# Reciprocal roots stored as sixteen bytes per partition, read back through a strided product, with every engine's steps in a new order

## The chip, the cores and the metric

One core of a Trainium2 chip runs the program once per call. The metric is device time in microseconds (us) of that core. Five engines work side by side, each on its own list of instructions in order: TensorE (PE, with its weight loads shown as PEld), VectorE (DVE), ScalarE (ACT), GpSimd (POOL) and SyncE (SP), which here does nothing but issue DMAs.

## The reference, cut to what matters

```
x  = x + tanh(g_xattn) * xattn(layernorm(x), ctx, ctx, Wq, Wk, Wv, Wo, bo, g)
x  = x + tanh(g_ffn)   * ffn(layernorm(x), w_gate, w_up, w_down)

xattn:  q, k, v projections over 128 channels, 8 heads of 64
        q = softmax over the head's 64 * scale;  k = softmax over the 1024 columns
        context = k v^T;  out = Wo (context^T q) + bo           # 128 x 1024 per batch
        norm = max(sqrt(sum over the 128 channels of out^2), 1e-12)
        out / norm * g * sqrt(128)
ffn:    ternary weights (sign after scaling by the mean absolute value, 2752 hidden)
        (x @ gate.T) * (x @ up.T) @ down.T
```

x and ctx have 16 batches of 128 channels x 1024 columns. The line that matters here is the norm: each of the 1024 columns of a batch has one reciprocal root, which must multiply all 128 channels, and channels lie on partitions.

## The kernel before, in words

The 16 batches go through the attention one after another, and in pairs (eight groups g) through the feed-forward part. A batch is handled in two halves `hf` of 512 columns from the output projection on. Groups 0 and 1 multiply gate and up directly (`gu`); groups 2 to 7 use stored sums of weight tiles (`store_form`, `load_form`, `product`, `evict`, `pair_mul`, `pair_hi`, `pair_lo`), and each group ends with `down`. The weights are summed, loaded again and quantised in the first 200 us (`wload`, `wsum`, `wquant`, `wsign`).

The path of one half, step by step:

- `outp` (PE) makes 128 x 512 outputs in PSUM; `yev` (ACT) writes them as `y` and their squares as `sq`, the two halves of the tile `ysq`.
- `ss` (PE, L1018): four products of a 128 x 128 piece of `sq` with a column of ones, so that the sum of column k*128+p lands at partition p, place k of a 128 x 4 piece.
- `ssg` (DVE, L1635) guards it; `rs` (POOL, L1819) takes the power -1/2 into `rsv`.
- `put_r` (SP, L793) stores the 128 x 4 values in the DRAM row `r_dram`, in the order of the columns: value k of partition p goes to place k*128+p, so each of the 512 values is a piece of 4 bytes on its own.
- `get_r` (SP, L798) waits until that store has landed (`r_stored`) and reads the row of 2 KB back to all 128 partitions, into `sq`.
- `x2m` (DVE, L1642) waits for it and computes y = sq * coefficient * y. `x2a` (POOL, L1826) adds it to the residual in `xb`, which frees `y` and `sq` for the next half's `yev`. After both halves follow the second layernorm (`ln2`, `rstd2`, `z`), its turn by DMA (`turn_z`, `turn_zs`) and the feed-forward part.

Other DMAs on SP's list stand between these: `turn_k` (L741), `turn_q` (L747) and `turn_c` (L734) turn the 16-bit halves of k, q and ctx by DMA transposes into `kT`, `eT` and `cT`, which PE's three-part products (L838 to L840) read; `load_form` (L789) fetches a 256 KB tile for one `product` (PE, L1078) into a ring of eight; `st_x2`, `reload` and `st_out` move rows. ACT issues the loads of x and ctx. `csum` (PE, L855) makes a range for the next batch's ctx.

The order is written out by hand: `WHEN` gives each step of each kind a number, `in_order` sorts all 3,724 steps by it, and `program` gives each engine its own steps in that order. An engine that stands at a wait issues nothing of what is behind it in its list.

Of the kernel before, what the change touches and what calls it, by code (L numbers as in the profile page):

```python
# [13 lines left out]
P = 128  # L14
# [95 lines left out]
    "kexp": [31, 32, 101, 106, 180, 210, 229, 230, 282, 378, 445, 446, 484, 630, 654, 686, 753, 779, 918, 950, 1067,  # L110
        1068, 1116, 1154, 1175, 1304, 1305, 1359, 1392, 1474, 1499, 1500, 1741, 1742, 1789, 1790, 1925, 1933, 1934,
        1996, 2135, 2199, 2217, 2246, 2350, 2374, 2375, 2404, 2546, 2614, 2650, 2677, 2813, 2814, 2819, 2842, 2974,
        3030, 3071, 3072, 3211, 3245, 3246, 3293],
    "ktr": [71, 87, 100, 117, 191, 209, 249, 258],
    "k_f": [58, 86, 111, 119, 181, 204, 247, 263],
    "kf_hi": [387, 416, 450, 477, 540, 662, 690, 758, 798, 909, 960, 980, 1077, 1098, 1121, 1226, 1270, 1321, 1340,
        1410, 1445, 1490, 1544, 1588, 1744, 1786, 1822, 1845, 1927, 1946, 2003, 2004, 2160, 2206, 2247, 2264, 2365,
        2386, 2437, 2474, 2554, 2620, 2667, 2687, 2815, 2816, 2841, 2860, 2990, 3041, 3088, 3118, 3223, 3247, 3248,
        3294],
    "kf_lo": [366, 415, 467, 486, 568, 658, 721, 749, 797, 915, 964, 981, 1070, 1095, 1159, 1237, 1276, 1332, 1358,  # L120
        1401, 1441, 1507, 1548, 1607, 1763, 1788, 1825, 1848, 1957, 1982, 2016, 2046, 2169, 2221, 2236, 2256, 2384,
        2410, 2434, 2471, 2571, 2623, 2675, 2695, 2789, 2792, 2849, 2895, 2983, 3039, 3086, 3102, 3230, 3240, 3262,
        3279],
    "turn_k": [376, 423, 478, 520, 611, 663, 756, 770, 869, 959, 979, 996, 1087, 1126, 1207, 1225, 1291, 1292, 1365,
        1442, 1460, 1511, 1552, 1585, 1766, 1782, 1835, 1838, 1941, 1966, 2006, 2044, 2168, 2198, 2257, 2270, 2387,
        2391, 2433, 2472, 2590, 2605, 2648, 2681, 2793, 2826, 2844, 2913, 3003, 3077, 3089, 3111, 3227, 3260, 3261,
        3310],
    "ctxk": [91, 153, 215, 276, 449, 588, 726, 845, 943, 1010, 1200, 1251, 1350, 1433, 1559, 1646, 1826, 1889, 2017,
        2083, 2228, 2294, 2432, 2505, 2657, 2719, 2854, 2921, 3104, 3138, 3265, 3336],
# [1785 lines left out]
```

## Time and profile before

| | us |
|---|---|
| median of 2 runs | 1638.73 (1635.12 and 1642.34) |
| profiled execution, its own time | 1629.88 |
| span of that execution, first to last instruction | 1628.1 |

The span and the rows below are of the profiled execution. Times are counted from its first instruction. The "chain" is the work that ended last, followed back from the last instruction, at each step to what released it or to what its engine did before. A DMA piece of the chain lasts from its issue to its landing. "SPq" is the issuing of a DMA on SP. "Idle before" an instruction, in square brackets, names what ended it.

### The profile page before, as it was taken

Reading aid. Unit: us, or ns where it says so; the run is one execution under the profiler, and the core shown is the slowest. Engines: PE = TensorE matmul, PEld = TensorE weight load, DVE = VectorE, ACT = ScalarE, POOL = GpSimd, SP = SyncE. Lnnn points to the kernel's source line nnn. Section 1 sums busy time; section 2 is a strip of 40 time slices with the busy share of each in tenths; the row PEclk is TensorE's granted clock in tenths of the full one; section 3 lists DMA queues with packets and bytes.
Section 4 is the critical chain, followed back from the end, with each engine's and each line's share of the span. In section 5 each row is a group of like instructions: output and inputs, shape, how many; then the busy total and the mean of one; then the engine's idle time right before and its main releaser. Section 6 shows DMA issues by size and latency. Waiting matters only on the chain.

```text
span 1628.1 us, 29984 instructions
## 1 busy us (share of the span) xinstructions
PE 1370.1 (84%) x12280; PEld 974.6 (60%) x12280; DVE 960.6 (59%) x1343; ACT 626.4 (38%) x879; POOL 573.4 (35%) x357
## 2 busy tenths in 40 slices
PE   5766497788979788888899897988799888888999
PEld 3543275554667447864387645965378645774894
DVE  6945575574778574676568563756558573532231
ACT  3865675652424323342234332433334343230120
POOL 0347634554254362333234351324134331322020
PEclk8997699899999899999999999989999999989999
DMA  9956999894755699784975875786777778643531
GB/s 357 333 150 211 217 339 230 186 176 110 129 111 137 97 214 213 157 175 85 181 152 145 143 172 99 220 174 109 127 188 178 106 148 138 169 111 89 151 126 39
DMA packets 422919, 268.43 MB, mean 165 GB/s; under 512 B 342720, under 2 KB 359488, under 8 KB 422784
## 3 DMA queue, kind: packets, MB, share of 16 engines
q1 hardware_dynamic: 415872, 241.36, 67.1%
q10 hardware_dynamic: 6912, 25.17, 4.7%
q8 instruction: 97, 1.59, 0.4%
q14 instruction: 38, 0.31, 0.1%
HBM read 160.76 MB, written 26.02 MB: 115 GB/s over the span
## 4 chain that ended last, share of the span: by engine, by line
PE 34%; DMA 26%; issue 13%; DVE 10%; POOL 8%; SPq 6%; ACT 2%; ACTq 0%; POOLq 0%; DVEq 0%
PE ps L1078 11%; PE ps L1127 11%; DMA r_dram<-rsv 8%; DMA kT<-k 7%; DMA eT<-p 4%; PE ps L838 3%; PE ps L839 3%; PE ps L840 3%; DMA ysq<-r_dram 3%; PE ps L1043 2%; POOL rsv L1819 2%; SPq L747 1%; POOL w_dn L1783 1%; POOL qs L1813 1%; DMA xb<-in_x 1%
## 5 line engine op out<-in xcount | busy, mean ns | idle before, releaser
L1127 PE MATMUL ps<-w_dn,inter_buf 128*128 128x512 fp8e4 x1376 | 312.9, 385 | 7.9 <-DVE fin L1756 4.5
L1127 PEld LDWEIGHTS ps<-w_dn,inter_buf 128*128 128x128 f16 x1376 | 135.9, 100 | 171.3 <-issue 10.1
L1043 PE MATMUL ps<-zT,w_gu 128*128 128x256 f16 x1664 | 195.1, 278 | 24.2 <-DVE gate L1738 20.5
L1078 PE MATMUL ps<-w_gu 128*128 128x128 f16 x2880 | 181.5, 223 | 26.2 <-DVE w_gu L1724 13.2
L1813 POOL TENSOR_TENSOR qs<-qs,q_stat 128x1024 f32<-128x1024 f32 x64 | 132.5, 2072 | 198.7 <-DVE q_stat L1624 198.5
L1043 PEld LDWEIGHTS ps<-zT,w_gu 128*128 128x128 fp8e4 x1664 | 165.5, 100 | 54.0 <-DVE gate L1738 22.4
L1078 PEld LDWEIGHTS ps<-w_gu 128*128 128x128 fp8e4 x2880 | 172.0, 101 | 31.5 <-issue 20.6
L1826 POOL TENSOR_TENSOR xb<-xb,ysq 128x512 f32<-128x512 f32 x32 | 47.6, 1488 | 311.1 <-DVE ysq L1642 292.8
L1869 POOL TENSOR_TENSOR w_gu<-w_gu 128x512 f32<-128x512 f32 x60 | 81.5, 1362 | 164.4 <-DVE w_gu L1724 113.4
L1078 PE MATMUL ps<-zT,w_gu 128*128 128x128 f16 x2176 | 134.1, 220 | 2.6 <-DMA w_gu<-forms 2.6
L1642 DVE SCALAR_TENSOR_TENSOR ysq<-ysq,small 128x512 f32<-128x512 f32 x32 | 23.9, 748 | 185.7 <-DMA ysq<-r_dram 185.7
L1078 PEld LDWEIGHTS ps<-zT,w_gu 128*128 128x128 fp8e4 x2176 | 126.7, 99 | 4.6 <-DMA w_gu<-forms 2.8
L1724 DVE SCALAR_TENSOR_TENSOR w_gu<-ps,w_gu 128x512 f32<-128x512 f32 x120 | 81.5, 686 | 74.9 <-PE ps L1078 71.1
L1139 ACT ACTIVATE k<-ek 128x1024 f16<-128x1024 f32 x56 | 58.9, 1052 | 167.9 <-DMA kT<-k 167.8
L838 PE MATMUL ps<-kT,cT 128*128 128x256 f16 x224 | 68.2, 304 | 55.2 <-DMA kT<-k 51.7
L1139 ACT ACTIVATE w_gu<-ps 128x512 f32<-128x512 f32 x90 | 52.7, 592 | 151.4 <-PE ps L1078 145.2
L1139 ACT ACTIVATE p<-qs 128x1024 f16<-128x1024 f32 x56 | 58.9, 1052 | 130.1 <-DMA eT<-p 92.8
L1381 DVE TENSOR_TENSOR k<-ek,k 128x1024 f16<-128x1024 f32 x56 | 75.0, 1340 | 51.6 <-ACT k L1139 51.6
L1819 POOL TENSOR_TENSOR rsv<-ssv,cst 128x4 f32<-128x4 f32 x32 | 44.7, 1396 | 156.0 <-DVE ssv L1635 156.0
L1384 DVE SCALAR_TENSOR_TENSOR p<-qs,p 128x1024 f16<-128x1024 f32 x56 | 75.2, 1344 | 30.1 <-ACT p L1139 29.9
L1622 DVE TENSOR_REDUCE q_stat<-qs 128x16 f32<-128x1024 f32 x64 | 77.5, 1210 | 18.9 <-ACT qs L1284 18.8
L1246 ACT ACTIVATE ek<-ps,kbias,k_unit 128x1024 f32<-128x1024 f32 x56 | 67.0, 1198 | 54.2 <-DVE kbias L1532 47.4
(193 smaller groups left out, 2627.3 us busy)
## 6 DMA issues: line engine op xcount, KB each, us to landing
w_gu<-forms SPq DMA_DIRECT2D x158, 256.0 KB, 3.9
ct_raw<-forms SPq DMA_DIRECT2D x52, 256.0 KB, 4.6
w_dn<-in_down_w SPq DMA_DIRECT2D x19, 512.0 KB, 7.7
xb<-in_x ACTq DMA_DIRECT2D x16, 512.0 KB, 6.8
ysq<-r_dram SPq DMA_DIRECT2D x32, 256.0 KB, 4.6
x_dram<-xb SPq DMA_DIRECT2D x16, 512.0 KB, 4.6
fin<-x_dram SPq DMA_DIRECT2D x32, 256.0 KB, 3.7
out<-fin SPq DMA_DIRECT2D x32, 256.0 KB, 3.9
```

The source lines that it names most:

```text
L838: nc.tensor.matmul(out_ap, a_h, b_h, start=start, stop=False)
L1043: last = nc.tensor.matmul(ps[:, rest_bank(g, j), s * T:s * T + T], w_gu[:, w, k, :], zT[:, h, k, :], start=(k == 0 and h == 0), stop=(k == ...
L1078: last = nc.tensor.matmul(o, form[:, c, k, :], moving(q, h, k), start=(fresh and c == 0 and k == 0 and h == 0), stop=(k == 3 and h == 1), ...
L1127: mm = nc.tensor.matmul(ps[:, down_bank(g, k), :], inter_of(g, j, u % 2, b), w_dn[:, j, hf * 512:hf * 512 + 512], start=(u == 0), stop=(u ...
L1139: return nc.scalar.activation(out_ap, in_ap, ACT.Copy, scale=scale)
L1381: return nc.vector.tensor_tensor(out_ap, a, b_ap, ALU.subtract)
L1384: return nc.vector.scalar_tensor_tensor(out=out_ap, in0=a, scalar=by, in1=b_ap, op0=ALU.mult, op1=ALU.subtract)
L1622: nc.vector.tensor_reduce(q_stat[:, u % 2, 1, :], q_tile(u), AX_X, ALU.add).then_inc(q_sum, 1)
L1724: nc.vector.scalar_tensor_tensor(out=out, in0=ps[:, slot_bank(g, s, q), :], scalar=B_SCALE, in1=add, op0=ALU.mult, op1=ALU.add).then_inc(e ...
L1813: nc.gpsimd.tensor_tensor(v, v, q_stat[:, u % 2, 1, :].unsqueeze(2).broadcast_to([P, 2 * HEADS, DH]), ALU.mult).then_inc(q_prob, 1)
L1819: nc.gpsimd.tensor_tensor(rsv[:, hf, :], ssv[:, hf, :], neg_half.broadcast_to([P, 4]), ALU.pow).then_inc(rs_ready, 1)
L1869: nc.gpsimd.tensor_tensor(v[:, :, 0, :], v[:, :, 0, :], v[:, :, 1, :], ALU.mult).then_inc(pair_muled, 1)
```

## The change

`put_r` stores the four values of a partition side by side, one piece of 16 bytes per partition, so that the row in DRAM is in the order p*4+k. `get_r` is not changed. `x2m` reads `sq` with a step of four elements (16 bytes) inside and one outside, so that value p*4+k meets column k*128+p of `y`. All numbers of `WHEN` are new; the steps themselves, their waits, buffers and the staging slots are the same.

```
 WHEN = {
...
-    "put_r": [164, 248, 349, 411, 673, 778, 935, 989, 1091, 1155, 1333, 1388, 1556, 1629, 1765, 1805, 1920, 1975,
-        2137, 2253, 2355, 2418, 2601, 2642, 2794, 2835, 3031, 3093, 3184, 3281, 3379, 3455],
-    "get_r": [196, 303, 374, 421, 692, 794, 972, 991, 1125, 1163, 1353, 1425, 1577, 1640, 1773, 1821, 1958, 1990,
-        2163, 2262, 2372, 2427, 2607, 2666, 2807, 2836, 3075, 3103, 3221, 3297, 3421, 3481],
...
+    "put_r": [178, 268, 362, 433, 671, 782, 900, 987, 1092, 1121, 1349, 1402, 1549, 1665, 1772, 1807, 1912, 1975,
+        2154, 2254, 2355, 2427, 2582, 2627, 2789, 2828, 3010, 3086, 3198, 3301, 3411, 3476],
+    "get_r": [250, 299, 376, 443, 686, 789, 963, 1023, 1097, 1126, 1357, 1407, 1587, 1686, 1779, 1836, 1949, 1981,
+        2157, 2262, 2364, 2438, 2599, 2643, 2804, 2830, 3014, 3113, 3265, 3318, 3438, 3479],
 }
...
             def put_r(i, hf):
                 wait(sp, rs_ready, 2 * i + hf + 1)
-                sp.dma_start(r_dram[2 * i + hf, :].rearrange("(k p) -> p k", p=P),
-                             rsv[:, hf, :], allow_slow_non_contiguous=True).then_inc(r_stored, 16)
+                sp.dma_start(r_dram[2 * i + hf, :].rearrange("(p k) -> p k", p=P), rsv[:, hf, :]).then_inc(r_stored, 16)
...
-                nc.vector.scalar_tensor_tensor(out=y, in0=sq, scalar=small[:, COEF_X:COEF_X + 1],
-                                               in1=y, op0=ALU.mult, op1=ALU.mult).then_inc(y_scaled, 1)
+                v = y.rearrange("c (k p) -> c k p", k=4)
+                nc.vector.scalar_tensor_tensor(out=v, in0=sq.rearrange("c (p k) -> c k p", k=4),
+                                               scalar=small[:, COEF_X:COEF_X + 1],
+                                               in1=v, op0=ALU.mult, op1=ALU.mult).then_inc(y_scaled, 1)
```

Counted from the two lists: of SP's 662 steps 157 stand at the same place in both orders, of PE's 897 444, of ACT's 788 165, of DVE's 1,029 183, of POOL's 351 117. Between a `put_r` and its `get_r` SP issues 69 other steps in all before and 51 after. Between `ssg` and its `x2m` DVE has 248 other steps before and 287 after. After the last `ss` PE's list is five products, 24 parts of `down`, three `gu`, 35 products and 24 parts of `down` before, and the same with two products in place of the first five after.

## Rows read from the trace of the kernel before

**Rows 1.** Three stretches of the span: us, busy us (x instructions), PE clock, DMA share, GB/s

```profile
core 0: us, PE busy (x) PEld busy (x) DVE busy (x) ACT busy (x) POOL busy (x), PEclk, DMA share, GB/s
0.00:200.00 200.00, 123.62 (x465) 73.26 (x466) 129.61 (x183) 119.62 (x159) 86.49 (x71) 0.80 0.82 253
200.00:1482.00 1282.00, 1103.74 (x10305) 800.24 (x10303) 793.27 (x1107) 485.70 (x685) 465.86 (x270) 0.94 0.75 158
1482.00:1628.10 146.10, 142.77 (x1516) 101.11 (x1513) 37.76 (x54) 21.05 (x36) 21.04 (x17) 1.00 0.36 105
```

**Rows 2.** The chain that ended last, shares of the span by line

```profile
by line: issue 13.2%; PE ps L1078 11.5%; PE ps L1127 11.0%; DMA r_dram<-rsv 7.7%; DMA kT<-k 7.3%; DMA eT<-p 4.4%; PE ps L838 2.7%; PE ps L839 2.6%; PE ps L840 2.6%; DMA ysq<-r_dram 2.5%; PE ps L1043 2.3%; POOL rsv L1819 1.7%; SPq L747 1.5%;
```

**Rows 3.** The chain in order of time (start, us): stores of the roots, and the end

```profile
170.71 11.31 DMA r_dram<-rsv
...
1104.42 8.23 DMA r_dram<-rsv
...
1377.67 10.78 DMA r_dram<-rsv
...
1482.36 37.52 PE ps L1127 x172
...
1525.12 62.53 PE ps L1078 x1120
```

**Rows 4.** Timeline of SP's queue in one such trip (start, us)

```profile
734.25 0.37 SPq L793 DMA_DIRECT2D r_dram<-rsv  x1
744.45 0.32 SPq L798 DMA_DIRECT2D ysq<-r_dram  x1
744.86 2.96 SPq L741 DMA_TRANSPOSE kT<-k  x1
```

**Rows 5.** Timeline of DVE in the same trip

```profile
732.12 1.22 DVE L1381 TENSOR_TENSOR k<-ek,k 128x1024 f16<-128x1024 f32 x1
...
747.73 0.75 DVE L1642 SCALAR_TENSOR_TENSOR ysq<-ysq,small 128x512 f32<-128x512 f32 x1 [8.28 <-DMA ysq<-r_dram]
```

**Rows 6.** Timeline of PE in the same trip

```profile
749.76 0.56 PE L855 MATMUL ps<-cmx,cst 128*128 128x1 f32 x2 [5.53 <-DVE qs L1616]
```

**Rows 7.** Waits of SP's queue: us in total, times, longest

```profile
SPq L798 <- DMA r_dram<-rsv: 179.7, 24, 10.0
...
SPq L741 <- DVE k L1381: 64.8, 19, 11.5
SPq L747 <- DVE p L1384: 52.0, 16, 10.3
```

**Rows 8.** Waits of the other engines: us in total, times, longest

```profile
DVE ysq L1642 <- DMA ysq<-r_dram: 185.7, 24, 12.9
```

**Rows 9.** Chain pieces of transfers issued right behind a store of the roots

```profile
790.85 11.06 DMA kT<-k
...
1466.87 11.84 DMA ct_raw<-forms
```

**Rows 10.** What the DMA engines moved from 1466.0 to 1479.0 us, in 40 slices

```profile
GB/s 0 0 0 0 5 1 101 113 88 0 0 0 0 0 6 107 82 13 19 13 38 38 32 44 25 32 19 38 19 19 13 32 32 25 25 101 208 366 403 403
```

**Rows 11.** DMA issues: out<-in, count, KB each, median us from issue to landing

```profile
w_gu<-forms SPq DMA_DIRECT2D x158, 256.0 KB, 3.9
ct_raw<-forms SPq DMA_DIRECT2D x52, 256.0 KB, 4.6
...
xb<-in_x ACTq DMA_DIRECT2D x16, 512.0 KB, 6.8
...
forms<-w_gu SPq DMA_DIRECT2D x60, 128.0 KB, 2.1
...
kT<-k SPq DMA_TRANSPOSE x56, 5.2
eT<-p SPq DMA_TRANSPOSE x56, 6.0
...
cT<-c SPq DMA_TRANSPOSE x14, 4.9
```

**Rows 12.** The costliest groups: shapes, count, busy us, mean ns, idle before and releaser

```profile
L1826 POOL TENSOR_TENSOR xb<-xb,ysq 128x512 f32<-128x512 f32 x32 | 47.6, 1488 | 311.1 <-DVE ysq L1642 292.8
...
L1642 DVE SCALAR_TENSOR_TENSOR ysq<-ysq,small 128x512 f32<-128x512 f32 x32 | 23.9, 748 | 185.7 <-DMA ysq<-r_dram 185.7
```

More of the change, by code:

```diff
@@ L110 @@
[L110 to L129, printed above, removed]
@@ L245 @@
-    "form": [357, 1112, 1113, 1119, 1171, 1172, 1191, 1234, 1279, 1288, 1289, 1290, 1339, 1343, 1344, 1390, 1440,
-        1462, 1477, 1478],
-    "load_form": [1517, 1518, 1519, 1533, 1534, 1535, 1538, 1547, 1557, 1558, 1574, 1575, 1576, 1579, 1580, 1581,
[11 rows of a table removed]
-    "product": [1568, 1569, 1596, 1597, 1598, 1613, 1614, 1615, 1621, 1631, 1632, 1642, 1647, 1652, 1663, 1664,
[11 rows of a table removed]
-    "evict": [1582, 1583, 1589, 1599, 1600, 1601, 1602, 1603, 1618, 1619, 1635, 1643, 1644, 1645, 1655, 1656, 1689,
[11 rows of a table removed]
-    "pair_mul": [1593, 1594, 1626, 1700, 1713, 1714, 1724, 1745, 1810, 1811, 2041, 2042, 2063, 2068, 2109, 2233,
[3 rows of a table removed]
@@ new lines @@
+    "cscale": [36, 69, 172, 307, 670, 996, 1072, 1323, 1684, 1880, 2072, 2290, 2508, 2743, 2933, 3120],
+    "c_hi": [212, 358, 685, 1061, 1081, 1315, 1685, 1875, 2043, 2310, 2525, 2759, 2917, 3183],
+    "c_lo": [209, 396, 681, 1045, 1090, 1348, 1712, 1901, 2079, 2321, 2534, 2761, 2936, 3178],
+    "ld_ctxT": [11, 202],
+    "turn_c": [319, 610, 824, 1117, 1266, 1510, 1763, 1968, 2151, 2346, 2504, 2811, 2895, 3268],
[4 rows of a table added]
+    "kmax": [6, 9, 103, 105, 163, 185, 186, 216, 283, 326, 437, 438, 496, 645, 652, 680, 745, 760, 857, 915, 1063,
+        1064, 1086, 1135, 1136, 1261, 1281, 1351, 1358, 1481, 1489, 1536, 1734, 1735, 1789, 1790, 1924, 1948, 1951,
+        1985, 2085, 2139, 2216, 2217, 2353, 2354, 2396, 2397, 2549, 2595, 2662, 2663, 2783, 2784, 2798, 2803, 2945,
+        3003, 3071, 3072, 3210, 3215, 3237, 3238],
@@ new lines @@
+    "kexp": [33, 34, 106, 107, 173, 217, 224, 237, 279, 385, 426, 456, 473, 646, 647, 695, 764, 772, 880, 955, 1067,
+        1068, 1099, 1159, 1163, 1290, 1303, 1339, 1341, 1452, 1474, 1509, 1740, 1751, 1799, 1800, 1920, 1954, 1955,
+        1979, 2120, 2177, 2220, 2221, 2360, 2384, 2385, 2409, 2542, 2607, 2670, 2671, 2813, 2814, 2820, 2822, 2956,
+        3032, 3074, 3075, 3212, 3214, 3253, 3254],
+    "ktr": [53, 97, 112, 126, 182, 208, 226, 260],
+    "k_f": [67, 93, 116, 123, 171, 201, 241, 269],
@@ new lines @@
+    "kf_hi": [397, 413, 430, 465, 549, 668, 702, 758, 826, 918, 961, 979, 1077, 1100, 1137, 1198, 1262, 1312, 1334,
+        1384, 1427, 1455, 1482, 1579, 1743, 1776, 1801, 1815, 1940, 1956, 2001, 2009, 2163, 2195, 2227, 2251, 2362,
+        2404, 2431, 2468, 2561, 2617, 2680, 2692, 2817, 2818, 2846, 2875, 2970, 3050, 3084, 3093, 3242, 3244, 3255,
+        3274],
+    "kf_lo": [387, 418, 457, 521, 562, 673, 697, 765, 829, 901, 950, 985, 1073, 1095, 1160, 1218, 1275, 1332, 1367,
+        1428, 1463, 1511, 1541, 1611, 1741, 1783, 1806, 1832, 1941, 1989, 2016, 2032, 2158, 2214, 2228, 2250, 2365,
+        2401, 2441, 2455, 2579, 2652, 2679, 2694, 2787, 2788, 2861, 2890, 3019, 3060, 3092, 3119, 3222, 3233, 3252,
+        3277],
@@ new lines @@
+    "turn_k": [386, 434, 476, 524, 591, 666, 767, 788, 807, 873, 972, 1005, 1089, 1104, 1182, 1247, 1254, 1299,
+        1383, 1422, 1443, 1505, 1547, 1590, 1742, 1787, 1805, 1837, 1963, 1966, 2006, 2035, 2121, 2244, 2245, 2289,
+        2350, 2383, 2426, 2461, 2539, 2612, 2634, 2654, 2790, 2805, 2847, 2879, 3024, 3077, 3088, 3114, 3211, 3276,
+        3282, 3299],
+    "ctxk": [104, 159, 213, 290, 453, 515, 724, 848, 968, 1017, 1204, 1284, 1379, 1467, 1563, 1628, 1829, 1867,
+        2036, 2067, 2256, 2299, 2423, 2499, 2667, 2703, 2891, 2923, 3106, 3145, 3262, 3319],
@@ new lines @@
+    "krec": [138, 251, 495, 725, 927, 1151, 1362, 1589, 1818, 2087, 2293, 2502, 2723, 2866, 3112, 3279],
+    "cc_hi": [156, 289, 569, 851, 1021, 1267, 1447, 1634, 1872, 2073, 2281, 2503, 2722, 2918, 3148, 3334],
+    "cc_lo": [144, 288, 571, 845, 1004, 1283, 1483, 1631, 1864, 2083, 2284, 2520, 2732, 2938, 3151, 3330],
+    "mprod": [170, 303, 554, 870, 1027, 1306, 1486, 1645, 1893, 2077, 2339, 2519, 2726, 2940, 3177, 3333],
+    "mev": [162, 300, 595, 868, 1029, 1300, 1485, 1640, 1873, 2110, 2311, 2529, 2737, 2941, 3163, 3341],
@@ new lines @@
+    "mabs": [600, 869, 1030, 1307, 1487, 1655, 1883, 2115, 2312, 2537, 2744, 2944, 3168, 3362],
+    "msum": [579, 893, 1034, 1331, 1500, 1675, 1923, 2129, 2352, 2568, 2760, 2998, 3184, 3361],
+    "mscale": [71, 249, 607, 888, 1047, 1316, 1520, 1707, 1922, 2124, 2314, 2577, 2746, 2968, 3172, 3369],
+    "m_hi": [627, 912, 1062, 1311, 1470, 1711, 1902, 2130, 2306, 2564, 2734, 3006, 3174, 3347],
+    "m_lo": [612, 896, 1057, 1322, 1526, 1717, 1925, 2131, 2320, 2584, 2751, 2997, 3173, 3385],
+    "ld_xq": [8, 158, 392, 576, 862, 1039, 1225, 1435, 1738, 1950, 2138, 2274, 2553, 2710, 2990],
[3 rows of a table added]
@@ new lines @@
+    "q_hi": [373, 537, 840, 990, 1197, 1394, 1667, 1905, 2128, 2253, 2538, 2681, 2949, 3245],
+    "q_lo": [352, 582, 821, 982, 1211, 1448, 1714, 1907, 2062, 2282, 2535, 2707, 2969, 3259],
[4 rows of a table added]
+    "qmax": [79, 80, 124, 125, 233, 234, 296, 318, 391, 408, 522, 525, 584, 698, 785, 809, 892, 939, 940, 994, 1003,
+        1088, 1178, 1184, 1239, 1393, 1421, 1438, 1548, 1582, 1583, 1668, 1746, 1830, 1831, 1882, 1978, 2019, 2020,
+        2116, 2152, 2186, 2271, 2272, 2412, 2449, 2450, 2563, 2598, 2646, 2673, 2708, 2816, 2851, 2852, 2950, 3034,
+        3035, 3095, 3096, 3270, 3284, 3312, 3392],
@@ new lines @@
+    "qsub": [81, 82, 127, 129, 252, 253, 297, 324, 427, 428, 528, 542, 597, 719, 803, 850, 902, 941, 959, 997, 1018,
+        1118, 1202, 1214, 1257, 1419, 1423, 1449, 1555, 1598, 1613, 1698, 1765, 1833, 1834, 1911, 1992, 2039, 2070,
+        2118, 2153, 2213, 2275, 2277, 2413, 2451, 2452, 2570, 2626, 2655, 2691, 2728, 2834, 2889, 2896, 2953, 3051,
+        3053, 3107, 3133, 3273, 3311, 3326, 3397],
+    "qexp": [75, 90, 160, 161, 272, 273, 338, 382, 420, 421, 527, 602, 687, 717, 823, 877, 954, 962, 967, 1036,
[3 rows of a table added]
@@ new lines @@
+    "qsum": [98, 110, 168, 184, 280, 281, 367, 368, 429, 446, 547, 651, 694, 774, 814, 863, 924, 970, 971, 1011,
[3 rows of a table added]
+    "qnorm": [49, 50, 51, 52, 284, 286, 361, 407, 451, 572, 585, 586, 705, 775, 876, 886, 945, 966, 981, 1006, 1007,
+        1127, 1241, 1242, 1309, 1416, 1417, 1550, 1551, 1647, 1703, 1715, 1768, 1896, 1897, 1947, 1994, 2031, 2050,
+        2143, 2162, 2222, 2322, 2326, 2351, 2399, 2400, 2548, 2666, 2698, 2755, 2756, 2819, 2927, 2975, 2987, 3030,
+        3127, 3195, 3213, 3292, 3374, 3399, 3421],
@@ new lines @@
+    "tr": [108, 157, 206, 207, 291, 295, 370, 371],
+    "e_f": [111, 143, 215, 218, 287, 317, 395, 401],
+    "qf_hi": [435, 511, 570, 690, 752, 843, 904, 949, 957, 1008, 1009, 1080, 1125, 1169, 1248, 1325, 1375, 1392,
+        1445, 1554, 1573, 1643, 1722, 1761, 1794, 1890, 1910, 1943, 2033, 2078, 2132, 2202, 2246, 2252, 2303, 2372,
+        2435, 2505, 2531, 2622, 2657, 2720, 2777, 2812, 2838, 2947, 2986, 3033, 3076, 3091, 3189, 3243, 3300, 3342,
+        3380, 3418],
+    "qf_lo": [493, 539, 580, 688, 766, 838, 898, 917, 947, 986, 1002, 1079, 1119, 1173, 1243, 1361, 1414, 1436,
+        1495, 1558, 1608, 1678, 1721, 1764, 1816, 1904, 1930, 1962, 2064, 2112, 2127, 2200, 2240, 2270, 2337, 2379,
+        2444, 2517, 2543, 2628, 2672, 2727, 2776, 2786, 2878, 2952, 2999, 3031, 3082, 3108, 3187, 3227, 3313, 3368,
+        3393, 3422],
@@ new lines @@
+    "turn_q": [507, 543, 654, 732, 797, 812, 844, 926, 980, 1028, 1056, 1096, 1120, 1165, 1282, 1366, 1388, 1439,
+        1524, 1546, 1635, 1700, 1706, 1778, 1863, 1879, 1898, 1944, 2074, 2086, 2101, 2178, 2260, 2291, 2349, 2358,
+        2466, 2500, 2547, 2583, 2651, 2677, 2754, 2782, 2894, 2926, 2974, 3047, 3085, 3160, 3182, 3248, 3355, 3356,
+        3365, 3457],
+    "outp": [179, 180, 190, 191, 254, 255, 256, 257, 353, 354, 355, 356, 374, 379, 380, 381, 621, 622, 623, 624,
[6 rows of a table added]
+    "yev": [211, 267, 383, 406, 667, 771, 928, 965, 1069, 1130, 1317, 1380, 1507, 1630, 1739, 1810, 1935, 1973,
[3 rows of a table added]
@@ new lines @@
+    "ssg": [187, 274, 378, 412, 672, 769, 903, 973, 1087, 1154, 1344, 1415, 1552, 1624, 1745, 1814, 1938, 2004,
[3 rows of a table added]
+    "ld_xr": [0, 328, 599, 726, 969, 1157, 1566, 1567, 1891, 1942, 2388, 2533, 2810, 2848, 3226, 3286],
[9 rows of a table added]
+    "zt_hi": [375, 460],
+    "zt_lo": [369, 466],
+    "z_hi": [890, 1042, 1413, 1444, 1865, 1866, 2265, 2288, 2592, 2733, 3149, 3150, 3480, 3500],
+    "z_lo": [899, 1040, 1457, 1479, 1841, 1857, 2297, 2298, 2632, 2735, 3152, 3153, 3475, 3493],
+    "turn_z": [948, 1046, 1453, 1473, 1868, 1869, 2302, 2325, 2678, 2724, 3154, 3155, 3551, 3570],
[6 rows of a table added]
@@ new lines @@
+    "down": [894, 895, 913, 914, 934, 935, 936, 951, 952, 989, 999, 1000, 1012, 1013, 1014, 1015, 1016, 1024, 1025,
[10 rows of a table added]
+    "gcopy": [489, 494, 516, 535, 548, 583, 596, 620, 658, 659, 696, 699, 731, 734, 776, 786, 811, 839, 856, 878,
+        879, 911, 1076, 1084, 1112, 1113, 1146, 1149, 1161, 1168, 1174, 1175, 1203, 1245, 1246, 1286, 1296, 1297,
+        1310, 1313, 1324, 1326, 1363, 1364, 1506, 1545, 1972, 1974, 2430, 2434, 2825, 2842, 3260, 3261, 3525, 3526],
+    "gmul": [506, 526, 540, 546, 551, 581, 608, 609, 660, 661, 692, 693, 747, 748, 781, 804, 813, 831, 846, 865,
+        866, 897, 1082, 1083, 1098, 1102, 1133, 1134, 1164, 1179, 1199, 1212, 1215, 1237, 1238, 1270, 1279, 1291,
+        1308, 1337, 1350, 1356, 1390, 1391, 1542, 1568, 1990, 1997, 2428, 2429, 2859, 2863, 3249, 3250, 3523, 3524],
@@ new lines @@
+    "store_form": [357, 718, 762, 867, 1129, 1144, 1145, 1147, 1148, 1162, 1200, 1201, 1227, 1228, 1229, 1230, 1251,
+        1252, 1253, 1263, 1264, 1265, 1353, 1354, 1376, 1381, 1396, 1403, 1404, 1405, 1406, 1454, 1480, 1493, 1494],
+    "form": [301, 1101, 1114, 1115, 1171, 1172, 1188, 1189, 1244, 1276, 1277, 1292, 1333, 1338, 1370, 1385, 1450,
+        1465, 1530, 1531],
+    "load_form": [1512, 1513, 1514, 1515, 1521, 1522, 1523, 1553, 1560, 1561, 1569, 1584, 1641, 1646, 1649, 1650,
[11 rows of a table added]
+    "product": [1574, 1575, 1576, 1577, 1580, 1593, 1594, 1595, 1596, 1599, 1616, 1617, 1636, 1639, 1651, 1652,
[11 rows of a table added]
@@ new lines @@
+    "zs_hi": [1469, 1490, 1877, 1878, 2341, 2342, 2748, 2747, 3171, 3196, 3516, 3517],
+    "zs_lo": [1528, 1529, 1884, 1885, 2393, 2394, 2774, 2780, 3206, 3207, 3519, 3520],
+    "turn_zs": [1543, 1544, 1874, 1895, 2424, 2425, 2779, 2832, 3185, 3186, 3577, 3580],
+    "reload": [874, 875, 964, 1055, 1268, 1269, 1488, 1504, 1609, 1610, 1900, 1903, 2155, 2317, 2318, 2382, 2550,
+        2693, 2750, 2797, 2973, 3111, 3234, 3235, 3495, 3496, 3533, 3574, 3705, 3708, 3711, 3712],
+    "finish": [925, 993, 1052, 1070, 1432, 1484, 1499, 1527, 1844, 1919, 1964, 1965, 2309, 2373, 2374, 2417, 2745,
+        2757, 2801, 2815, 3137, 3170, 3229, 3230, 3497, 3501, 3521, 3522, 3694, 3719, 3722, 3723],
@@ new lines @@
+    "st_out": [958, 1043, 1240, 1260, 1458, 1468, 1498, 1570, 1870, 1894, 2013, 2113, 2313, 2371, 2464, 2465, 2730,
+        2731, 2860, 2919, 3147, 3180, 3434, 3435, 3527, 3530, 3610, 3695, 3706, 3709, 3715, 3718],
+    "lmax": [37, 38, 39],
+    "lsum": [43, 44, 46],
+    "lscale": [45, 62, 66],
+    "l_hi": [56, 57, 58],
+    "l_lo": [63, 96, 285],
+    "wpart": [222, 223, 665],
+    "wtotal": [214, 235, 684],
+    "wscale": [225, 230, 689],
+    "consts": [5],
+    "prod": [32],
+    "gains": [54],
@@ new lines @@
+    "wload": [12, 13, 14, 15, 16, 17, 18, 19, 20, 21, 22, 23, 24, 25, 26, 27, 28, 29, 30, 31, 61, 76, 77, 78, 83,
[5 rows of a table added]
+    "wsum": [42, 40, 41, 59, 55, 64, 73, 74, 85, 86, 87, 100, 109, 113, 114, 115, 119, 118, 120, 121, 134, 135, 137,
+        136, 147, 149, 148, 164, 165, 166, 167, 188, 196, 198, 189, 197, 200, 203, 199, 204, 227, 228, 229, 236,
+        501, 563, 564, 555, 578, 587, 577, 588, 589, 590, 593, 594, 592, 634, 635, 636, 637, 638, 655, 639, 656,
+        657],
+    "wquant": [174, 177, 192, 193, 194, 219, 220, 231, 232, 248, 258, 306, 308, 309, 310, 320, 321, 329, 339, 340,
+        341, 342, 343, 409, 410, 415, 416, 417, 440, 445, 447, 448, 449, 450, 481, 502, 503, 504, 505, 541, 565,
+        566, 567, 568, 625, 626, 632, 700, 701, 708, 715, 727, 728, 729, 756, 759, 770, 773, 799, 800, 847, 922,
+        929, 930, 931, 932],
```

122 lines of the change are left out of this document (19 added, 103 removed), and 212 rows, old and new, of the table WHEN.

## The prediction, made before any run of the changed kernel

> **What bounds the kernel now.** I read the stretches first, because the whole-span average mixes three kinds of work [rows 1]. In the first 200 us the DMA engines are the fullest (share 0.82) and PE has work for 123.6 us: weights are loaded and quantised. In the last 146.1 us PE is busy 142.8: nothing in this change can shorten that, only break it. Between them lie 1282 us with PE busy for 1103.7, so 178.3 us idle (86.1% busy) although no engine is full. This is a stage bound by waits in a ring of engines, so the chain is the next view [rows 2]: beside the products, its largest DMA item is the store of the roots, `r_dram<-rsv`, with 7.7% of the span.
>
> The chain in order of time shows that item as 13 pieces, 125.0 us together, so 9.6 us each; the shortest is 8.23 and the longest 11.31 [rows 3]. 2 KB take that long. One trip shows what the time does [rows 4 to 6]. The store is issued at 734.25; `get_r`, next on SP, is issued at 744.45 because it waits for the landing. Behind it stands `turn_k`, whose data were finished at 733.3 [rows 5] and which leaves at 744.86 [rows 4]: 11.5 us late for a reason that is not its own. DVE stands 8.28 us at `x2m` [rows 5], and PE stands 5.53 us because DVE's next step is behind `x2m` [rows 6]. Over the run SP stands at `get_r` for 179.7 us in 24 of 32 trips [rows 7], and DVE stands at `x2m` for 185.7 us in 24 [rows 8].
>
> There is a second loss. Transfers issued right behind a store of roots come late: eight chain pieces (three `kT`, one `eT`, one `cT`, two form loads, one load of x) took 92.6 us together, the last being a form load of 11.84 us [rows 9], where the medians of the same kinds add up to 41.8 [rows 11]. In that last case one slice is 0.325 us, and for 18 slices, from 1471.5 to 1477.4 us, the engines moved 13 to 44 GB/s, before 366 and 403 [rows 10]: the store holds up what is behind it. Excess: 92.6 - 41.8 = 50.8 us.
>
> **The change, part by part.**
>
> *The store.* 512 pieces of 4 bytes become 128 of 16; the bytes and the one issue stay. No row shows such a store. From below: a store of 128 KB from all partitions lands in 2.1 us [rows 11]. From above: the old one at its shortest, 8.23 [rows 3]. If the part over 2.1 goes with the number of pieces, it is 2.1 + (8.23 - 2.1)/4 = 3.6 us. I take 3.6, as it is nearer to the row with the same partitions and few pieces; the ends are kept. On the chain that is 13 x (9.6 - 3.6) = 78 us (between 13 x 7.5 = 98 and 13 x 1.4 = 18).
>
> By the Trainium skill, DMA: Bandwidth & Descriptors, section Specifications, transfers under 512 bytes make the engine read, modify and write. Both the old and the new pieces are below that. If it costs by the piece, a quarter remains, as I take it; if it cost by the transfer, the landing would stay, which is the slower rival below. No row here tells the two apart.
>
> *What is behind the store.* If the hold-up shrinks as the landing does, by 6.0/9.6, then 50.8 x 0.62 = 32 us of the excess goes. Together 78 + 32 = 110 us of chain.
>
> *What is late next.* SP already finds the data of 19 `turn_k` and 16 `turn_q` not ready [rows 7], 35 of 112 [rows 11], or 31%. So at most some 69% of what is freed reaches the end; other engines have waits of their own, and I take 60%, between 50 and 69: 110 x 0.6 = 66 us. Against PE: the middle would be 1282 - 66 = 1216 us with the same 1103.7 busy, 90.8%, between today's 86.1% and the 97.7% of the end [rows 1]. That is possible without anything new.
>
> *`x2m` with a step of 16 bytes.* The straight product takes 0.748 us for 512 elements [rows 12]. No row shows a VectorE operand with such a step. Below: no loss, 0.748, or a gain, which nothing suggests. Above: 1.488 us, the slowest row on the same 128x512 shape, the POOL addition [rows 12]. I take 0.748, being the same engine and operation. At the upper end it is 0.74 x 32 = 24 us of DVE, busy in the middle for 793 of 1282 us [rows 1]; on the chain at most 21 trips x 0.74 = 15.5, by 0.6 some 9 us.
>
> The Trainium skill speaks against this edit: SBUF — State Buffer, section Specifications (TRN2), gives lines of 16 bytes and full bandwidth only with two hits or more per line; this step hits each line once. [...]
>
> *The new order.* All numbers change, so it has to be weighed by what stands between. On SP 51 other issues instead of 69 stand between a store and its `get_r`: less is done under the landing, so the landing must really be short. On DVE 287 steps instead of 248 lie between `ssg` and `x2m`: that hides more of the trip. The queues still pass the same groups in the same sequence, and PE's end is the same list but for three products, which at 62.53 us for 35 [rows 3] are 5.4 us less cover for batch 15's last normalisation and turns; the remaining cover is two products and 37.5 us of `down` [rows 3]. The shorter trip gives back 6.0 of it, so I book nothing; if that cover is gone, up to 5 us. Other moves (form stores, quantisations among the first 200 us) I book at nothing with an uncertainty of some 15 us either way, as the work is the same and no single one of them shows a new queue.
>
> **Sum.** The profiled execution took 1629.9 (span 1628.1 plus 1.8 around it), 8.8 us under the median of 1638.7. 1629.9 - 66 = 1564 on its scale, and 1638.7 - 66 = 1572.7, or 1573, on the scale of the medians, which I forecast: 4.0% less.
>
> **The rivals.** About 2% is what a measurement of this kernel can tell from no change: 1606 to 1671.
>
> *The next wait takes it all* (17%). The landing falls, but the turns, the form ring and DVE's queue are late by nearly as much. For it: 31% of the turns wait for data already. Against it: the single trip, where kT's data lay ready for 11.5 us and PE and DVE both stood. If only 20% of 110 us remains, 22 us: 1617.
>
> *More than I take* (11%). The landing is 2.1 us and nothing comes late: 98 + 50.8 = 149 us of chain at 80%, 119 us: 1520. Against it: the middle would be 95% busy, nearly like the end, which has no attention in it.
>
> *The landing stays, in an order that counts on less* (12%, the slower side). If what costs is the round trip to DRAM or the transfer and not its pieces, each landing is still 9.6 us, and 18 issues that were done under it now stand behind it. At the width of a `kT` issue in the trip, 2.96 us [rows 4], that is up to 53 us of SP, and at 0.37 us 7 us; the middle, 30 us, ends at 1669, the upper end at 1692. It decides from a landing of about 8.7 us upwards: below, 30/32 = 0.9 us per trip is earned back. For it: 2 KB are very little. Against it: the 128 KB store lands in 2.1 us, so DRAM alone is not what costs. Half of it lies over 1671.
>
> **How the numbers follow.** Forecast (1540 to 1606) 60%, the next wait 17%, more 11%, the landing stays 12%. Faster by over 2%: 60 + 11 = 71%. Within 2%: 17 + 6 = 23%. Slower: 6%. The range 1530 to 1630 leaves out most of "more" below and of "stays" above, some 20% in all. It spans gains of 9 to 109 us; the two ends of the landing alone give 11 (18 x 0.6) and 59 (98 x 0.6), and the strided product's upper end moves the forecast by 9.
>
> **What would show it.** Right: SP's wait at `get_r` falls from 179.7 us to under 80; issue to `get_r` where SP stands is 3 to 4 us; `r_dram<-rsv` falls from 7.7% of the chain to under 3%; DVE's wait at `x2m` falls from 185.7 to about 100; PE is busy 89 to 92% of the middle; the end keeps its 146 us. Wrong: landings over 6 us (the store was mis-sized); landings short and the time not (the next wait: then `turn_k` and `turn_q` waiting for DVE's data take its place); `x2m` over 1 us (the step costs); a middle as long as now with the waits elsewhere (the order).

## The result, and the profile after

The changed kernel takes 1389.3 us (median of 11 runs, 1382.2 to 1391.7) against 1633.0 for the one before (10 runs): a ratio of 0.850, interval 0.8477 to 0.8523. That is 15% less where I forecast 4.0%, and outside the range. The direction was right, and the size was wrong by more than a factor of three. The profiled execution has a span of 1380.4 us.

The same three stretches as in [rows 1], for the changed kernel, now cut where the first `gu` product starts and where the last 24 + 3 + 35 + 24 parts of PE's list begin, and after it the same cut of the kernel before (us, busy us per engine, PE clock, DMA share, GB/s):

```profile
0.00:172.40 172.40, 118.91 (x460) 72.14 (x461) 130.49 (x186) 119.35 (x159) 88.10 (x73) 0.83 0.87 294
172.40:1235.07 1062.67, 1045.97 (x10310) 776.85 (x10309) 796.44 (x1102) 484.43 (x684) 457.24 (x267) 1.00 0.80 189
1235.07:1380.40 145.33, 142.02 (x1512) 100.66 (x1510) 38.65 (x55) 22.00 (x37) 22.15 (x19) 1.00 0.39 113
```

```profile
0.00:199.40 199.40, 123.02 (x460) 72.79 (x461) 129.11 (x182) 119.02 (x159) 85.89 (x70) 0.80 0.83 254
199.40:1482.36 1282.96, 1104.70 (x10310) 801.01 (x10309) 793.77 (x1107) 486.30 (x686) 466.46 (x271) 0.94 0.75 158
1482.36:1628.10 145.74, 142.41 (x1512) 100.81 (x1510) 37.76 (x54) 21.05 (x36) 21.04 (x17) 1.00 0.37 106
```

The end is the same. The start is 27 us shorter, and that came with the store: with the store alone (e1 below) it is 169.7 us. The middle is 220.3 us shorter, in two parts. PE's idle time there goes from 178.3 to 16.7 us, and PE's busy time from 1104.7 to 1046.0 with the same instructions, because the granted clock goes from 0.94 to 1.00 of full speed. The 0.94 is a mean over stretches at 2.4 and at 1.2 GHz. In the trip of [rows 4 to 6] it is 1.00 from 730 to 740 us and 0.70 from 750 to 760, behind PE's standing of 5.53 us. A PE that no longer stands is also a faster PE: the first part is 161.6 us, the second 58.7.

SP's waits, as in [rows 7], then DVE's, as in [rows 8], and the DMA issues, as in [rows 11]:

```profile
SPq L741 <- DVE k L1380: 56.0, 21, 5.7
SPq L747 <- DVE p L1383: 40.7, 18, 7.9
SPq L797 <- DMA r_dram<-rsv: 33.8, 16, 8.9
```

```profile
DVE ysq L1642 <- DMA ysq<-r_dram: 26.7, 14, 7.9
```

```profile
kT<-k SPq DMA_TRANSPOSE x56, 4.9
eT<-p SPq DMA_TRANSPOSE x56, 5.1
...
r_dram<-rsv SPq DMA_DIRECT2D x32, 2.0 KB, 2.5
```

The store of the roots lands in 2.5 us (I took 3.6). SP stands at `get_r` for 33.8 us instead of 179.7, and DVE at `x2m` for 26.7 instead of 185.7. The turns did not begin to wait for their data in its place: 96.7 us for `turn_k` and `turn_q` together, against 116.8. In the old trace the line of this store has no landing time; that its pattern takes some 10 us is seen from its chain pieces [rows 3], from SP's standing [rows 4] and from run e7 below (9.7). One trip now, on SP's queue (start, us), to set beside [rows 4]:

```profile
624.29 0.33 SPq L793 DMA_DIRECT2D r_dram<-rsv  x1
624.66 0.46 SPq L789 DMA_DIRECT2D w_gu<-forms  x1
625.16 1.49 SPq L789 DMA_DIRECT2D ct_raw<-forms  x1
627.55 0.32 SPq L797 DMA_DIRECT2D ysq<-r_dram  x1
```

Two form loads go out under the landing, and `get_r` follows 3.3 us after the store, where it was 10.2.

### The profile page after: what moved, and what is told of

It is laid out like the page before. It is cut to its first block and busy times, and to the rows that moved or that the text cites. A ratio compares the mean times of both kernels' runs of the same rounds, so it can differ in the third digit from the quotient of the medians.

```text
span 1380.4 us, 29984 instructions
## 1 busy us (share of the span) xinstructions
PE 1306.9 (95%) x12280; PEld 949.6 (69%) x12280; DVE 965.6 (70%) x1343; ACT 625.8 (45%) x879; POOL 567.5 (41%) x357
## 5 line engine op out<-in xcount | busy, mean ns | idle before, releaser
L1126 PE MATMUL ps<-w_dn,inter_buf 128*128 128x512 fp8e4 x1376 | 304.3, 379 | 1.4 <-issue 1.4
L1814 POOL TENSOR_TENSOR qs<-qs,q_stat 128x1024 f32<-128x1024 f32 x64 | 126.8, 1985 | 160.2 <-DVE q_stat L1623 159.7
L1042 PE MATMUL ps<-zT,w_gu 128*128 128x256 f16 x1664 | 190.7, 275 | 0.1
L1077 PE MATMUL ps<-w_gu 128*128 128x128 f16 x2880 | 173.4, 219 | 2.2 <-ACT w_gu L1138 0.9
L1077 PEld LDWEIGHTS ps<-w_gu 128*128 128x128 fp8e4 x2880 | 164.9, 98 | 4.8 <-issue 2.6
L1827 POOL TENSOR_TENSOR xb<-xb,ysq 128x512 f32<-128x512 f32 x32 | 42.2, 1318 | 166.1 <-DVE ysq L1642 166.1
L1605 DVE TENSOR_REDUCE q_stat<-ps 128x16 f32<-128x1024 f32 x64 | 77.3, 1218 | 14.4 <-PE ps L839 11.1
L1522 DVE TENSOR_REDUCE kmx<-ps 128x1 f32<-128x1024 f32 x64 | 77.4, 1209 | 10.2 <-PE ps L839 10.0
L1383 DVE SCALAR_TENSOR_TENSOR p<-qs,p 128x1024 f16<-128x1024 f32 x56 | 70.3, 1255 | 11.1 <-ACT p L1138 10.9
```

Source lines behind the costliest of these rows:

```text
L1042: last = nc.tensor.matmul(ps[:, rest_bank(g, j), s * T:s * T + T], w_gu[:, w, k, :], zT[:, h, k, :], start=(k == 0 and h == 0), stop=(k == ...
L1077: last = nc.tensor.matmul(o, form[:, c, k, :], moving(q, h, k), start=(fresh and c == 0 and k == 0 and h == 0), stop=(k == 3 and h == 1), ...
L1126: mm = nc.tensor.matmul(ps[:, down_bank(g, k), :], inter_of(g, j, u % 2, b), w_dn[:, j, hf * 512:hf * 512 + 512], start=(u == 0), stop=(u ...
L1383: return nc.vector.scalar_tensor_tensor(out=out_ap, in0=a, scalar=by, in1=b_ap, op0=ALU.mult, op1=ALU.subtract)
L1522: nc.vector.tensor_reduce(kmx[:, col], pair(proj_bank(i, p)), AX_X, ALU.max, negate=True).then_inc(k_maxed, 1)
L1605: nc.vector.tensor_reduce(q_stat[:, u % 2, 0, :], per_head(pair(proj_bank(i, u))), AX_X, ALU.max).then_inc(q_max, 1)
```

## The experiments

Ratios are to the kernel before, on the same chip; where a time is worked out from a ratio below, it is on the 1633 us of the result.

**Which part did it: the store or the order?** The first run (e1) has the new `put_r` and `x2m` with the old `WHEN`; the second (e2) has the new `WHEN` with the old `put_r` and `x2m`. Of each edit only the line of the store is shown.

```
 # e1: WHEN of before, and
+sp.dma_start(r_dram[2 * i + hf, :].rearrange("(p k) -> p k", p=P), rsv[:, hf, :]).then_inc(r_stored, 16)
 # e2: WHEN of after, and
+sp.dma_start(r_dram[2 * i + hf, :].rearrange("(k p) -> p k", p=P), rsv[:, hf, :], ...).then_inc(r_stored, 16)
```

> The 16-byte store and the strided product in the order of before. Theory A (the store frees about what its chain pieces said, and the order makes the rest): 1550 to 1585 us. Theory B (the store alone does it, my sum was too small by itself): 1390 to 1450. Theory C (the order does it): 1600 or more. In all of them the store lands in 2 to 4 us and the strided product takes 1.14 us.

> The new order with the 4-byte store and the straight product. Theory A: 1600 to 1680, since SP and DVE stand as before and less is done under each landing. Theory B: 1600 to 1640. Theory C: under 1500. SP stands at get_r for 180 to 250 us under A and B.

Measured: the store alone 0.8621 (0.8552 to 0.869), the order alone 0.9714 (0.9642 to 0.9786). The middle of the first, and SP's waits of both:

```profile
169.70:1263.38 1093.68, 1052.28 (x10310) 777.28 (x10309) 803.43 (x1107) 486.48 (x685) 467.11 (x271) 0.99 0.79 185
```

```profile
SPq L741 <- DVE k L1380: 53.8, 17, 8.5
SPq L747 <- DVE p L1383: 41.6, 17, 9.9
...
SPq L797 <- DMA r_dram<-rsv: 14.1, 12, 2.5
```

```profile
SPq L798 <- DMA r_dram<-rsv: 199.4, 27, 10.6
```

Theory B: the store, with its strided product, does 225 us by itself. The order takes a further 1.4% off (0.850 against 0.862): PE's idle time in the middle goes from 41.4 to 16.7 us. With the old store, where SP stands for 199.4 us, the order is still 2.9% faster: 1586 us, under the 1600 that theories A and B gave it. My slower rival said that an order with less under the landing would cost 7 to 53 us if the landing stayed. The second run is that case, and it did not come.

**Why does one store of 2 KB cost 225 us: because SP stands, or because of what is held up?** Each is put back into the first run (old order, 16-byte store). To make SP stand without small pieces, more 16-byte stores are made one after another, each waited for, ahead of `get_r`. To hold up without standing, a 4-byte store that nobody waits for goes out behind the real one, or behind `get_r`. Left out below is one wait before the first of the extra stores, for the constants that they carry.

```
 # e3 (EXTRA = 3), e6 (EXTRA = 1)
 def get_r(i, hf):
     wait(sp, r_stored, 16 * (2 * i + hf + 1))
+    for e in range(EXTRA):
+        n = EXTRA * (2 * i + hf) + e
+        sp.dma_start(r_spare[n, :].rearrange("(p k) -> p k", p=P), small[:, BO:BO + 4]).then_inc(r_extra, 16)
+        sp.wait_ge(r_extra, 16 * (n + 1))
 # e4: at the end of put_r; e5: at the end of get_r
+    sp.dma_start(r_spare[2 * i + hf, :].rearrange("(k p) -> p k", p=P), small[:, BO:BO + 4], ...).then_inc(r_extra, 16)
```

> Order of before, 16-byte store, and ahead of each get_r three more stores of 16-byte pieces one after another, each waited for, so that SP stands some 10 us per half as before but nothing holds up the DMA engines; the three stores carry constants to a spare row. If SP's standing is what cost: 1600 to 1650, as before. If the hold-up of transfers behind the 4-byte pieces is what cost: within 30 us of the run with the 16-byte store alone.

> Order of before, 16-byte store, and right behind it one store of 512 pieces of 4 bytes with constants to a spare row that nobody waits for until the end. SP stands only for the short landing, but whatever is behind the 4-byte pieces is held up. If the hold-up is what cost: 1600 to 1650. If SP's standing is what cost: within 30 us of the run with the 16-byte store alone.

> Order of before, 16-byte store; the unawaited store of 512 pieces of 4 bytes (constants, spare row) now goes out right behind get_r, so the row is read back undisturbed and only what is behind get_r on SP's queue is held up. Theory trip (what costs is the time from the root to x2m, through SP's and DVE's standing): within 40 us of the run with the 16-byte store alone, 1410 to 1465. Theory hold-up (the turns and form loads behind the small pieces come late, and that costs): 1550 or more.

> Order of before, 16-byte store, one more 16-byte store to a spare row waited for ahead of each get_r, so the landing SP stands for is some 4.5 us instead of 2.2 (three more made it about 9 and 164 us more time). If every one of the 32 trips pays nearly its whole landing: 164/3 = 55 us over the 16-byte store alone, 1460 to 1500. If only the trips of a chain pay and slack takes the first microseconds (what I forecast): under 1445.

| old order, 16-byte store, and | ratio | SP stands for these landings, us | at 1633 us |
|---|---|---|---|
| nothing (e1) | 0.8621 | 14.1 | 1408 |
| one more store in series (e6) | 0.8913 | 106.6 | 1455 |
| three more in series (e3) | 0.9621 | 208.3 | 1571 |
| 4-byte store behind `get_r`, unawaited (e5) | 0.9589 | 19.1 | 1566 |
| 4-byte store ahead of `get_r`, unawaited (e4) | 1.0361 | 37.5 | 1692 |
| the kernel before | 1 | 179.7 | 1633 |

SP's waits of the run with three more (the 208.3 us are these three lines), and of the one with one more:

```profile
SPq L804 <- DMA r_spare<-small: 144.0, 64, 7.3
...
SPq L806 <- DMA r_spare<-small: 45.0, 32, 2.5
...
SPq L804 <- DMA r_dram<-rsv: 19.3, 14, 2.8
```

```profile
SPq L806 <- DMA r_spare<-small: 90.1, 32, 7.7
...
SPq L804 <- DMA r_dram<-rsv: 16.5, 14, 2.1
```

SP's waits at `get_r` in the run with the 4-byte store behind the read:

```profile
SPq L799 <- DMA r_dram<-rsv: 19.1, 14, 2.9
```

By what was expected of them, e5 came out as written for the hold-up. e3 and e6 fell between their two cases, and e4 above both of its own.

A longer trip costs 163 us (e3), and what is behind it is not held up there: the turns of k land in a median of 4.9 us, as in e1 (5.0). From 14.1 to 208.3 us of standing, 194 us, that is 0.84 us of time per us, with all 32 trips lengthened. The first 92 us cost 48 (0.52 per us), the next 102 cost 116 (1.14 per us): there is slack at first, and none after it. Part of the cost is PE's clock: its mean is 0.931 in e3 against 0.973 in e1, and PE is busy 1360.6 us against 1311.2 with the same instructions. The row comes back later in e3 as well, and DVE stands 198.0 us at `x2m` against 32.1 in e1. Whether it is SP's standing or the late row that costs, these runs do not tell apart.

The small pieces that nobody waits for cost 158 us (e5), with SP standing at `get_r` for only 19.1. The waits of the e1 run, then of the run with the hold-up behind the read:

```profile
ACT k L1138 <- DMA kT<-k: 76.3, 26, 9.9
...
ACT p L1138 <- DMA eT<-p: 59.1, 20, 6.7
...
DVE ysq L1642 <- DMA ysq<-r_dram: 32.1, 12, 5.2
```

```profile
ACT k L1145 <- DMA kT<-k: 125.4, 23, 14.6
...
DVE ysq L1649 <- DMA ysq<-r_dram: 89.5, 23, 13.1
ACT p L1145 <- DMA eT<-p: 86.9, 22, 10.1
```

ScalarE waits longer for the turn of the last k to leave its buffer. That wait shows that the turns are late, not why: it is 125.4 us in e3 too, where the turns go out late and do not land late. Nor is e5 the hold-up of the turns alone. The read in front of the small pieces is slower as well (a median of 5.1 us and at most 13.0, against 4.4 and 7.0 in e1), and DVE stands 89.5 us at `x2m`. In e6 about the same wait there, 85.2 us, came with 48 us of time; by that, an estimate, some 110 of the 158 us come by way of the turns and the form loads.

So neither theory was right alone: a longer trip costs some 160 us, and small pieces behind the read cost some 160 us. In the kernel before both are there and come to 225 together, so they overlap. In e4 the read of the row is behind the small pieces as well and lands in a median of 11.4 us instead of 4.4; that run has a long trip and the hold-up too, and is slower than before.

**What makes the small pieces slow: their number or their neighbours?** In one run, ahead of each `get_r`, a store of constants to a spare row is waited for, in four patterns in turn. Shown is where each goes; the last carries one value of a partition, the others four.

```
+r_four[n, :].rearrange("(k p) -> p k", p=P)                         # 512 pieces of 4 bytes, a row of 2 KB
+r_eight[n, :].rearrange("(a p b) -> p a b", p=P, b=2)               # 256 pieces of 8 bytes, 2 KB
+r_apart[n, :].rearrange("(k p w) -> p k w", p=P, w=16)[:, :, 0]     # 512 pieces of 4 bytes, 64 bytes apart
+r_one[n, 0:P].rearrange("(p k) -> p k", k=1)                        # 128 pieces of 4 bytes, 512 bytes
```

> Order of before, 16-byte store, and ahead of each get_r one store of constants to a spare row that is waited for, in turn: 512 pieces of 4 bytes side by side, 256 of 8, 512 of 4 each 64 bytes from the next, 128 of 4. Read is the time from issue to get_r. If landing goes with the number of pieces: about 8.5, 5, 8.5 and 2.5 us. If it is pieces that share a stretch of DRAM that wait for each other: about 8.5, 5, 2 to 4, and 2.5 to 4.

The DMA issues of that run (count, KB, median us to landing):

```profile
r_dram<-rsv SPq DMA_DIRECT2D x32, 2.0 KB, 2.3
...
r_four<-small SPq DMA_DIRECT2D x8, 2.0 KB, 9.7
r_eight<-small SPq DMA_DIRECT2D x8, 2.0 KB, 4.0
r_apart<-small SPq DMA_DIRECT2D x8, 2.0 KB, 3.6
r_one<-small SPq DMA_DIRECT2D x8, 0.5 KB, 8.3
```

It is the neighbours. 128 pieces of 4 bytes side by side take 8.3 us, nearly as long as 512 of them (9.7), where both cases had 2.5 to 4; 512 pieces at 64 bytes from each other take 3.6. With 16, 8 and 4 pieces in 64 bytes the landing is 9.7, 4.0 and 2.3 us. So what tells slow from fast is how close the pieces lie, not how many they are.

Nor do they keep the DMA engines at work. In the kernel before, the store issued at 1377.67 takes 10.78 us [rows 3]. The engines' busy tenths from 1377.6 to 1388.6 us, in slices of 0.275 us:

```profile
DMA  9943603992000000009000000000000000000000
```

Behind the first ten slices one is busy: for some 8 us the store has not landed and the engines show next to no work. What the pieces wait for in that time is not shown.

**Is the hold-up of the same kind, and is it the queue's?** Two variants of e5: the pieces 64 bytes apart, and the neighbouring pieces on ScalarE's DMA queue.

```
 # e10
+    sp.dma_start(r_spare[2 * i + hf, :].rearrange("(k p w) -> p k w", p=P, w=16)[:, :, 0], small[:, BO:BO + 4], ...)
 # e11: in yev, behind the squares
+    nc.scalar.dma_start(r_spare[2 * i + hf, :].rearrange("(k p) -> p k", p=P), small[:, BO:BO + 4], ...)
```

> As the run with the unawaited 4-byte store behind the read, but its 512 pieces lie 64 bytes from each other (they landed in 3.6 us where neighbours took 9.7). If the hold-up comes from neighbours waiting for each other: near the run with the 16-byte store alone, ratio 0.86 to 0.89. If it comes from the number of small pieces in the DMA engines: near the run with neighbours, 0.94 or more.

> The unawaited store of 512 neighbouring 4-byte pieces goes out on ScalarE's DMA queue, right after the squares of each half, instead of on SP's. If the hold-up is of a queue alone: only the loads of x and ctx on ScalarE's queue are late, ratio 0.86 to 0.89. If it is of the DMA engines or of the DRAM, whichever queue: 0.93 or more.

Measured: 0.8683 (0.8627 to 0.8739) apart, and 0.9661 (0.9598 to 0.9723) on the other queue. Apart, the same number of pieces costs next to nothing beside e1's 0.8621; so it is not the extra issues that cost in e5. On the other queue the neighbours cost no less than on SP's own (0.9589). Their way there is not quite the same, as SP's 16-byte stores now come behind them and SP stands 85.3 us at `get_r`. Whether what is shared is the DMA engines or the DRAM is not told apart.

**Where should the step of four elements be?** It is at `x2m` in the change; in e8 it is in the weight loads of `ss`, in e9 in ScalarE's reading of PSUM when it writes the squares. Both have the new order, and `x2m` is straight again in both, which is left out below.

```
 # e8
+last = nc.tensor.matmul(ps[:, OUT, k:k + 1], sq.rearrange("c (p k) -> c k p", k=4)[:, k, :], ones, start=True, stop=True)
 # e9
+nc.scalar.activation(sq.rearrange("c (k p) -> c k p", k=4), ps[:, OUT, :].rearrange("c (p k) -> c k p", k=4), ACT.Square, ...)
```

> New order and 16-byte store, but the sums of squares are taken over columns p*4+k (a step of four elements in the weight loads of ss), so the row in DRAM is in column order and x2m is straight again. x2m back from 1.14 to 0.75 us. If the step costs nothing that matters where PE is full: ratio 0.84 to 0.855, the same as the changed kernel (0.85). If DVE's 0.39 us per half reach the end: 5 to 12 us faster, ratio 0.842 to 0.847. The weight loads of ss with the step may take more than their 0.19 us; if they double, 256 x 0.19 = 49 us of weight loads beside the products, at most 10 us on the way.

> New order and 16-byte store, but ScalarE reads its PSUM source with the step of four and writes the squares in the row's order, so the sums, the row and x2m are all straight. ScalarE is busy 45% of the span, so an instruction that grows by up to 0.4 us should not be seen, while x2m goes back from 1.14 to 0.75 us. If the half's trip reaches the end: 3 to 10 us faster than the changed kernel, ratio 0.843 to 0.848. If PE at 98% of the middle is all that counts: 0.848 to 0.853, no difference.

The step's instructions in the tile `ysq` (ns min/median/max): PE's weight loads and products in e8, then ScalarE's squares and `x2m` in e9, then `x2m` of the changed kernel:

```profile
L1017 PEld LDWEIGHTS ps<-cst,ysq x256: 307/329/332, 71.6 to 1256.5; 128*128 128x128 f32 x128
L1017 PE MATMUL ps<-cst,ysq x256: 167/372/373, 72.0 to 1256.5; 128*128 128x1 f32 x128
```

```profile
L1312 ACT ACTIVATE ysq<-ps,small,y_unit x32: 763/770/792, 69.6 to 1237.6; 128x512 f32<-128x512 f32 x32
...
L1642 DVE SCALAR_TENSOR_TENSOR ysq<-ysq,small x32: 736/750/1372, 82.5 to 1250.2; 128x512 f32<-128x512 f32 x32
```

```profile
L1642 DVE SCALAR_TENSOR_TENSOR ysq<-ysq,small x32: 1120/1142/2081, 82.9 to 1240.8; 128x512 f32<-128x512 f32 x32
```

e8 is slower than the change, 0.8633 (0.8612 to 0.8655) against 0.850, and slower than I expected in either case: the weight loads take 0.329 us instead of 0.192, the products behind them 0.372 instead of 0.250, and PE's busy time goes up by 25 us, from 1306.9 to 1332.2. e9 is the same as the change, 0.8504 (0.8462 to 0.8546): 0.39 us of DVE per half, 12 us in all, taken away at no cost elsewhere, gives nothing that these runs can tell. Neither beats the changed kernel.

## Why the prediction was wrong, point by point

*What bounds the kernel.* Right in kind: waits bound the middle, and the largest of them went with the store of the roots (e1).

*The store's landing.* 3.6 us forecast, 2.5 measured; the ground was wrong. I let the time go with the number of pieces. It goes with how many of them are neighbours.

By the Trainium skill, DMA: Bandwidth & Descriptors, section Specifications, a transfer under 512 bytes is read, modified and written. The landings of e7 go neither by the transfer (2.3 us and 9.7 for the same 2 KB) nor by the piece (3.6 and 9.7 for the same 512).

*The sum, which is the step that failed.* I priced the trips by the 13 pieces of the chain that bear the store's name, 78 us, and the hold-up by eight more, 32 us, and let 66 of the 110 us come out of PE's idle time in the middle. The store alone takes 219 us off the profiled span (e1): 137 us of that idle time, 52 us of PE's busy time there and 30 us in the start. The last two had no term in my sum, and the first alone is more than all my 110 us of chain. Put back one at a time, the longer trip costs 163 us and the small pieces 158.

The chain follows one way back through the program; a trip that is not on it is not free. Lengthening all 32 trips costs 0.84 us per us that SP stands; how that divides among the trips is not shown.

And the chain's largest item was 13.2% of "issue" [rows 2], 215 us, which I passed over. One of its pieces, and what POOL and DVE show at its end:

```profile
301.94 13.68 issue
```

```profile
315.67 1.26 POOL L1826 TENSOR_TENSOR xb<-xb,ysq 128x512 f32<-128x512 f32 x1 [13.72 <-DVE ysq L1642]
```

```profile
314.83 0.75 DVE L1642 SCALAR_TENSOR_TENSOR ysq<-ysq,small 128x512 f32<-128x512 f32 x1 [10.35 <-DMA ysq<-r_dram]
```

This "issue" is POOL standing at `x2a` for `x2m`, which stood for the roots: a trip under another name. Thirteen pieces of "issue" are over 5 us, 112.6 us together; six of them, 58 us, end at `x2a` standing for `x2m`, and in three of the six `x2m` had itself stood for the row. [Rows 12] had the sum of that standing, 292.8 us at `x2a` for `x2m`; with the store alone it is 131.8, and "issue" is 8.2% of 1408.7, or 116 us. How much of the other pieces was this store is not shown.

*The discount for what is late next.* I kept 60%. Nothing took the place: `turn_k` and `turn_q` find their data late 35 times before, 34 with the store alone and 39 after, for 116.8, 95.4 and 96.7 us. Such waits stayed, and the gain came all the same; their share of the turns is no limit on what reaches the end.

*PE's work as fixed.* I held the middle's 1103.7 us for a floor, and 95% as the most that could be. It ends at 98.4% of 1062.7, and the floor itself came down by 58.7 us as the granted clock went from 0.94 to 1.00.

*`x2m`.* I took 0.748 us with an upper end of 1.488; it is 1.142. That was one of my signs of being wrong, and it is not why: in e9 it is 0.750 again and the time is the same. The 21 trips of its upper end stand in no row; the chain has 13 of the store.

The Trainium skill's rule of two hits per line of 16 bytes (SBUF — State Buffer, section Specifications (TRN2)) has the direction right. The step of 16 bytes costs VectorE 0.39 us on 512 elements and TensorE's weight load 0.137 us on 128.

*The order.* Booked at nothing; it gives 1.4% with the new store and 2.9% with the old. The end kept its length.

*The rivals.* "More than I take" came nearest, at 1520 with 11%, and was 131 us too slow as well. The two that ended higher were both wrong.

## What to carry to other kernels

When one short wait recurs in a ring of engines that each work in order, price it by all its occurrences, not by those that the chain names. Before discounting anything, look up on which engine a chain's "issue" lies and what that engine's waits name there. The cheapest test is to lengthen the wait by a known amount and to look at the slope. A store that scatters single elements so that many lie side by side in DRAM cost twice here, to who waits for it and to who is behind it; give each partition one run of 16 bytes and put the step on an engine that has time for it, not on the one that bounds.
